# Moving conversions and a range check of the edge targets from VectorE to ScalarE in a graph block kernel

## The edit

ACT now converts the targets to f32 and casts their low bits to bf16, before it takes its first sums. DVE reads the bases straight from the integer targets. The centring of the targets on DVE moves from behind the last one-hots to behind the early statistics of the block `EARLY - 1`. ACT then makes two passes over the centred targets ahead of the last copy of counts. Each is a Relu of plus or minus the value less 31.5, with the sum taken by accumulation. The sum of the two excesses takes the place of the maximum, the minimum and their two small steps on DVE.

```diff
@@ -181,6 +182,7 @@
         lo_b, hi_b = (cut(EP // 2).bitcast(BF16).rearrange("p (q k g) -> p q k g", q=NQ, k=K8) for _ in range(2))
         X = cut(WH * K * P // 2).bitcast(BF16).rearrange("p (m g) -> p m g", g=P)
         junk = cut(CH * D // 2).bitcast(BF16).rearrange("p (k d) -> p k d", k=CH)
+        wide = junk.rearrange("p k d -> p (k d)")[:, 0:ET]
         G_f = G[:, :, :].rearrange("p k f -> p (k f)")
         ohd = G_f.rearrange("p (s v t) -> p s v t", s=2, v=NV)
         part_lo, part_hi = (G_f[:, 2 * ET * k:2 * ET * (k + 1)].bitcast(I32) for k in range(2))
@@ -1059,6 +1061,17 @@
             arena[:, 100 * k:100 * k + NT] for k in range(9))
         s_sum, s_dif, s_m2 = (arena[:, 900 + 100 * k:900 + 100 * k + (NCH - NCA) * CH] for k in range(3))
 
+
+        def whole(of):
+
+            n_ = (NQ - 1) * CG
+            yield (of[:, 0:n_ * K].rearrange("p (q g k) -> p q k g", q=NQ - 1, k=K), slice(0, NQ - 1), n_)
+            yield (of[:, n_ * K:NG * K].rearrange("p (q g k) -> p q k g", q=1, k=K), slice(NQ - 1, NQ), NG - n_)
+
+        def tail(of):
+            return of[:, NG * K:ET].unsqueeze(1).unsqueeze(3)
+
+        last_g = NG - (NQ - 1) * CG
 
         @block.sync
         def _(sp):
@@ -1231,6 +1244,7 @@
             pool.memset(ones[:, :], 1.0).then_inc(S["consts_made"], 1)
             pool.memset(ones_b[:, :], 1.0).then_inc(S["consts_made"], 1)
             pool.memset(lnb[:, :], 10 * math.log(2.0)).then_inc(S["consts_made"], 1)
+            pool.memset(edge_b[:, :], -(W - 1) / 2.0).then_inc(S["consts_made"], 1)
             pool.memset(xr[:, NT - 1, :], 0.0).then_inc(S["xpad"], 1)
 
             pool.wait_ge(S["sidx0"], 16)
@@ -1330,10 +1344,34 @@
                 nc.scalar.activation(tb[:, u % SLOTS, :, D:2 * D], rc[:, u % NRC, :, :],
                                      ACT.Copy).then_inc(S["t_mid"], 1)
 
+            def low_parts():
+
+                act.wait_ge(S["dst"], 16)
+                nc.scalar.activation(dst_f, dst_i, ACT.Copy).then_inc(S["dst_c"], 1)
+                act.wait_ge(S["deg_pad"], 4)
+                act.wait_ge(S["deg_part"], 1)
+                for of, at_, n_ in whole(part_lo):
+                    nc.scalar.activation(lo_b[:, at_, 0:K, 0:min(n_, CG)], of, ACT.Copy).then_inc(S["lo_c"], 1)
+                nc.scalar.activation(lo_b[:, NQ - 1:NQ, 0:TAILT, last_g:last_g + 1], tail(part_lo),
+                                     ACT.Copy).then_inc(S["lo_c"], 1)
+
+            def outside():
+
+                act.wait_ge(S["mid_c"], 2)
+                settle()
+                for n_, sign in enumerate((1.0, -1.0)):
+                    nc.scalar.activation(wide, dst_f, ACT.Relu, scale=sign, bias=edge_b[:, :],
+                                         accum_out=mx[:, n_:n_ + 1]).then_inc(S["out_c"], 1)
+                    act.wait_ge(S["out_c"], n_ + 1)
+
             act.preload_act_table_set("natural_log_exp_and_others")
+            act.wait_ge(S["consts_made"], 4)
+            low_parts()
             sums(0)
             squares(0)
             for q_ in range(NQ):
+                if q_ == NQ - 1:
+                    outside()
                 counts_out(q_)
                 c = 1 + q_ // 2
                 if c < 4:
@@ -1351,7 +1389,7 @@
                 n[0] += 1
 
             n = [0]
-            act.wait_ge(S["consts_made"], 3)
+            act.wait_ge(S["consts_made"], 4)
             act.wait_ge(S["deg_c"], 1)
             guess(deg[:, :], a_gd)
             act.wait_ge(S["cols"], 4)
@@ -1447,8 +1485,7 @@
             dve.wait_ge(S["deg_pad"], 4)
             step = chain("base_f")
             dve.wait_ge(S["dst"], 16)
-            step(V.tensor_copy(dst_f, dst_i))
-            step(V.tensor_copy(base_f, dst_f[0:1, 0:ET:K]))
+            step(V.tensor_copy(base_f, dst_i[0:1, 0:ET:K]))
             step(V.tensor_copy(base_i[:, :], base_f))
             step(V.tensor_scalar(high_t, base_i[:, :], LB.bit_length() - 1, None, ALU.logical_shift_right))
             step(V.tensor_copy(high_f[:, 0:NG + 1], high_t))
@@ -1456,19 +1493,6 @@
             part = chain("deg_part")
             part(V.tensor_scalar(part_lo, dst_i, LB - 1, None, ALU.bitwise_and))
             part(V.tensor_scalar(part_hi, dst_i, LB.bit_length() - 1, None, ALU.logical_shift_right))
-            def whole(of):
-
-                n_ = (NQ - 1) * CG
-                yield (of[:, 0:n_ * K].rearrange("p (q g k) -> p q k g", q=NQ - 1, k=K), slice(0, NQ - 1), n_)
-                yield (of[:, n_ * K:NG * K].rearrange("p (q g k) -> p q k g", q=1, k=K), slice(NQ - 1, NQ), NG - n_)
-
-            def tail(of):
-                return of[:, NG * K:ET].unsqueeze(1).unsqueeze(3)
-
-            last_g = NG - (NQ - 1) * CG
-            for of, at_, n_ in whole(part_lo):
-                part(V.tensor_copy(lo_b[:, at_, 0:K, 0:min(n_, CG)], of))
-            part(V.tensor_copy(lo_b[:, NQ - 1:NQ, 0:TAILT, last_g:last_g + 1], tail(part_lo)))
             dve.wait_ge(S["base_b"], 4)
             highs = pb[6][:, 0:NG + 1]
             for (of, at_, n_), q_ in zip(whole(part_hi), (NQ - 1, 1)):
@@ -1478,11 +1502,12 @@
                                          [P, q_, K, n_ // q_]), ALU.subtract))
             part(V.tensor_scalar(hi_b[:, NQ - 1:NQ, 0:TAILT, last_g:last_g + 1], tail(part_hi), highs[:, NG:NG + 1], None,
                                  ALU.subtract))
+            dve.wait_ge(S["lo_c"], 3)
             dve.wait_ge(S["const"], 64)
             V.tensor_copy(iota_w[:, :], iota[:, 0:W]).then_inc(S["iota_w"], 1)
             V.tensor_copy(ident_b[:, :], ident[:, :]).then_inc(S["iota_w"], 1)
             dve.wait_ge(S["iota_w"], 2)
-            dve.wait_ge(S["consts_made"], 3)
+            dve.wait_ge(S["consts_made"], 4)
             def onehots(q_):
 
                 wait(dve, S["deg_ps"], (q_ - 1) * NBK)
@@ -1496,10 +1521,24 @@
                 for k in range(CH):
                     V.bn_stats(bns[:, (c - NCA) * CH + k, :], xr[:, c * CH + k, :]).then_inc(S["bn"], 1)
 
+            def centred():
+
+                mid = chain("mid_c")
+                dve.wait_ge(S["dst_c"], 1)
+                mid(V.scalar_tensor_tensor(dst_f[:, 0:NG * K].rearrange("p (g k) -> p g k", k=K),
+                                           dst_f[:, 0:NG * K].rearrange("p (g k) -> p g k", k=K), -half,
+                                           bases[:, 0:NG].unsqueeze(2).to_broadcast([P, NG, K]), ALU.add, ALU.subtract))
+                mid(V.tensor_scalar(dst_f[:, NG * K:ET], dst_f[:, NG * K:ET], -half, bases[:, NG:NG + 1], ALU.add,
+                                    ALU.subtract))
+
+            bases = pb[7][:, 0:NG + 1]
+            half = (W - 1) / 2.0
             for q_ in range(NQ):
                 onehots(q_)
                 if 1 <= q_ <= EARLY:
                     stats(NCA + q_ - 1)
+                if q_ == EARLY - 1:
+                    centred()
 
             dve.wait_ge(S["sidx0"], 16)
             V.tensor_scalar(s_i, sidx[:, 0:NSE], P - 1, None, ALU.bitwise_and).then_inc(S["s_lo"], 1)
@@ -1524,13 +1563,6 @@
 
             n_range = [0]
             step = chain("range", n_range)
-            bases = pb[7][:, 0:NG + 1]
-            half = (W - 1) / 2.0
-            step(V.scalar_tensor_tensor(dst_f[:, 0:NG * K].rearrange("p (g k) -> p g k", k=K),
-                                        dst_f[:, 0:NG * K].rearrange("p (g k) -> p g k", k=K), -half,
-                                        bases[:, 0:NG].unsqueeze(2).to_broadcast([P, NG, K]), ALU.add, ALU.subtract))
-            step(V.tensor_scalar(dst_f[:, NG * K:ET], dst_f[:, NG * K:ET], -half, bases[:, NG:NG + 1], ALU.add,
-                                 ALU.subtract))
             step(V.tensor_scalar(dloc[:, :], dst_f, half, None, ALU.add))
             for c in range(NCA + EARLY, NCH):
                 stats(c)
@@ -1556,10 +1588,8 @@
 
             windows()
             step = chain("range", n_range)
-            step(V.tensor_reduce(mx[:, 0:1], dst_f, AX, ALU.max))
-            step(V.tensor_reduce(mx[:, 1:2], dst_f, AX, ALU.min))
-            step(V.tensor_scalar(mx[:, 1:2], mx[:, 1:2], -1.0, -half, ALU.mult, ALU.add))
-            step(V.tensor_scalar(mx[:, 2:3], mx[:, 0:1], -half, mx[:, 1:2], ALU.add, ALU.max))
+            dve.wait_ge(S["out_c"], 2)
+            step(V.tensor_tensor(mx[:, 2:3], mx[:, 0:1], mx[:, 1:2], ALU.add))
             for first, end in LATER:
                 step(V.tensor_scalar(lim[:, first:end], lim[:, first:end], 2.0 * P, None, ALU.add))
             step(V.tensor_tensor(lim, lim, base_f, ALU.subtract))
```

More of the change, by code:

```diff
@@ L163, in build @@
         lnb = sb("lnb", [P, 1])
+        edge_b = sb("edge_b", [P, 1])
         rsum, rneg, rsq = (sb(n, [P, CH]) for n in ("rsum", "rneg", "rsq"))
@@ L257, in build @@
         S = {n: sem("s_" + n) for n in (
-            "iota_w deg_c colg const weights dst xpad ast base_f base_b range range_v range_t flag flag_c "
```

(7 more changed lines are left out.)

## The program it belongs to

```python
# x: (12500, 256); src, dst: (212500,), sorted by dst
xn = _layernorm(x)
# _L0_gnn_ref(xn, ...)
H = l2_normalize_rows(xn)
XW = H @ W_gcn
deg = segment_sum(ones_like(dst), dst, num_segments=n)
dinv = rsqrt(maximum(deg, 1e-30))
norm = dinv[src] * dinv[dst]
z_local = segment_sum(XW[src] * norm[:, None], dst, num_segments=n) + b_gcn
z_global = beta / n * (H @ (H.T @ H) @ W_V)
gnn = l2_normalize_rows(relu(z_local + z_global))
x = x + gnn + _L0_mix_ref(xn)        # linear attention, 8 heads
x = x + _L0_ffn_ref(_layernorm(x))   # shared and expert networks
```

## Where the time went without the edit

| | before |
|---|---|
| time, median of 3 runs | 2327.52 us (2324.06 to 2329.95) |
| the profiled execution: time, span | 2320.91 us, 2318.7 us |
| busy PE / DVE / ACT / POOL | 1911.2 / 1393.9 / 949.2 / 1652.6 us |
| granted TensorE clock, mean | 0.953 |
| chain that ended last | POOL 40%, PE 23%, issue 19%, DMA 9%, DVE 6%, ACT 1% |
| ACT, one pass of 128x512 f32 (L477), mean | 597 ns |

### Its profile

How to read it: one execution, slowest core, us unless ns; L and a number is a source line. 1 busy time by engine, 2 the same in 40 slices (tenths; PEclk the granted TensorE clock), 3 DMA queues, 4 the chain that set the end, 5 groups by cost and what they waited for, 6 DMA issues and landing times.

```text
span 2318.7 us, 51414 instructions
## 1 busy us (share of the span) xinstructions
PE 1911.2 (82%) x16790; PEld 1378.1 (59%) x16790; DVE 1393.9 (60%) x4852; ACT 949.2 (41%) x2520; POOL 1652.6 (71%) x1693
## 2 busy tenths in 40 slices
PE   4007988889889998857989899999989999898777
PEld 4004665666556665545666666666667666666555
DVE  9796655555465555434656566666666566665544
ACT  6673444444344444312434343434434344343323
POOL 7747777767777777777777777777777777777760
PEclk9999999999999999978999999999999999999989
DMA  9796666666666665655656565566566666665650
GB/s 317 262 370 205 195 187 177 190 182 189 179 174 187 190 186 167 186 167 161 177 170 174 171 178 172 163 174 180 167 173 172 174 173 178 173 173 171 174 162 15
DMA packets 186395, 425.38 MB, mean 183 GB/s; under 512 B 36323, under 2 KB 102926, under 8 KB 186110
## 3 DMA queue, kind: packets, MB, share of 16 engines
q0 software_dynamic: 107072, 331.26, 49.9%
q1 hardware_dynamic: 79038, 90.56, 12.0%
HBM read 380.41 MB, written 41.28 MB: 182 GB/s over the span
## 4 chain that ended last, share of the span: by engine, by line
POOL 40%; PE 23%; issue 19%; DMA 9%; DVE 6%; ACT 1%; SPq 1%; DVEq 0%; POOLq 0%; ACTq 0%
POOL G L295 40%; DMA G<-table,sidx 6%; PE bank L314 5%; PE bank L469 4%; PE bank L782 4%; DMA table<-G 2%; PE bank L650 1%; SPq L1073 1%; PE bank L405 1%; PE bank L515 1%; PE bank L901 1%; PE bank L933 1%; DMA zT<-in_x 1%; PE bank L908 1%; PE bank L771 1%
## 5 line engine op out<-in xcount | busy, mean ns | idle before, releaser
L295 POOL DMA_INDIRECT G<-table,sidx x1591 | 1541.7, 969 | 561.6 <-issue 517.0
L314 PE MATMUL bank<-oh,G 128*128 128x64 bf16 x9546 | 346.9, 200 | 223.4 <-DMA G<-table,sidx 208.5
L314 PEld LDWEIGHTS bank<-oh,G 128*128 128x128 bf16 x9546 | 327.2, 102 | 270.6 <-issue 139.6
L469 PE MATMUL bank<-wkv,arena 128*128 128x512 f32 x784 | 371.2, 618 | 0.0
L782 PE MATMUL bank<-arena,w 128*128 128x256 f32 x1176 | 290.6, 400 | 0.0
L782 PEld LDWEIGHTS bank<-arena,w 128*128 128x128 f32 x1176 | 231.0, 200 | 57.9 <-issue 24.8
L469 PEld LDWEIGHTS bank<-wkv,arena 128*128 128x128 f32 x784 | 150.9, 204 | 151.5 <-issue 151.5
L791 ACT ACTIVATE arena<-bank,hb 128x256 f32<-128x256 f32 x294 | 122.9, 469 | 274.0 <-PE bank L782 273.8
L495 DVE TENSOR_REDUCE arena<-arena 128x16 f32<-128x1024 f32 x98 | 119.4, 1218 | 178.4 <-ACT arena L480 178.4
L650 PE MATMUL bank<-mp,arena 128*128 128x512 f32 x392 | 188.8, 605 | 0.0
L301 DVE TENSOR_TENSOR oh<-dloc,iota_w 128x448 bf16<-128x448 bf16 x228 | 141.3, 620 | 11.7 <-issue 11.6
(11 more groups left out here) (261 smaller groups left out, 3020.7 us busy)
## 6 DMA issues: line engine op xcount, KB each, us to landing
G<-table,sidx POOLq DMA_INDIRECT x1591
arena<-in_x SPq DMA_DIRECT2D x194, 128.0 KB, 3.3
table<-G SPq DMA_DIRECT2D x49, 384.0 KB, 5.1
out_rows<-arena SPq DMA_DIRECT2D x97, 128.0 KB
zT<-in_x SPq DMA_DIRECT2D x13, 896.0 KB, 14.4
arena<-stash SPq DMA_DIRECT2D x10, 896.0 KB, 5.9
stash<-w POOLq DMA_DIRECT2D x23, 384.0 KB, 5.9
arena<-srow SPq DMA_DIRECT2D x10, 448.0 KB, 4.6
```

The costliest lines, as they stand in the source:

```text
L295: pool.indirect_dma_start(G[:, s * K + j, :], None, table, bass.IndirectOffsetOnAxis(ap=sidx[:, n:n + 1], axis=0)).then_inc(S[f"gat{s}"], 16)
L314: last = nc.tensor.matmul(AGG[s][:, c, :], G[:, s * K + j, o_:o_ + P], oh[:, s, j, :], start=(j == 0 and part == 0 and c == 0), stop=(j == ...
L469: last = nc.tensor.matmul(pb[bank][:, :], ttk[:, s, c, :], wkv[:, c, half * INNER:(half + 1) * INNER], start=(c == 0), stop=(c == 1))
```

## A guess before measuring

DVE was taken to set the pace ahead of the table stage, DMA engines from its middle on. 6.2 us at the degrees, 5.5 at the first table write, 4 kept: 2323.5 us, range 2318.5 to 2328.5 us.

## Measured

Change in run time: -0.36%.

The changed kernel takes 2320.18 us (median of 10 runs, 2314.52 to 2325.24) against 2327.80 us for the kernel before, run beside it (median of 10, 2324.06 to 2332.86). The ratio is 0.9964 with a 95% interval of 0.9953 to 0.9975. That is 8.4 us less (0.0036 x 2327.8), between 5.8 and 10.9 us.

The account below looks back on a forecast made before the run.

Parts of the forecast that it names:

- The case given 0.77: Whole kernel: a time within 0.3% of before, chance 0.77, against 0.19 for faster and 0.04 for slower.
- The lead ahead of x: DVE ahead of the sixth early statistics block: about 3.4 us from conversion and casts, spent in a longer wait.
- The prediction's count: DVE behind the wait for x: centring (2.1 us) and reductions (4.1 us together) gone, degrees reached 6.2 us earlier.
- ACT's slack: ACT's 6.2 us wait for the degrees, used up by the added work: 5.5 us at the first table write.
- The table stage: Between first table write and gathers: half of a lead lost where transfers bind, 4 of 5.5 us kept.
- the chain of gathers: Behind the table stage: it should carry the 4 us lead to the end.
- The way to a slower kernel: ACT's passes and casts, some 8 us, delay counts and last statistics in full: table 2 us late, 2330 us.

Follow-up runs that it names:

- the second run of the whole change: The changed kernel, unaltered, compared again with the kernel before on another chip: ratio 0.9961 (0.9950 to 0.9972), 9.1 us less.

## Review

### Why the prediction was right in direction and range, and too small in its size

**The main cause.** DVE's opening part, which ends with the flag of the range check, sets when the stage that writes the table can start. The change ends that part 6.66 us earlier (flag at 69.24 us, before 75.90), POOL's first gather of table rows starts 5.31 us earlier, and the kernel is 8.4 us faster (ratio 0.9964, 0.9953 to 0.9975). With three reductions, 5.8 us, put back on DVE and all else of the change kept, the gain fell to 1.2 us (3.7 less to 1.4 more), while the whole change beside it gained 9.1 us (6.5 to 11.6). So the gain is the shorter path on DVE. Why it is 8.4 us at the end and not the 5.31 us of the first gather stays open (see The end).

**The direction and the range.** The prediction was 4 us less, 2323.5 us, with 2318.5 to 2328.5 us as its range. The time, 2320.18 us, lies in it, because the range reaches 5 us to either side: the gain was twice the forecast. Of the 4.4 us that were missing, 1.3 us are seen at the first gather (5.31 us earlier, where 4 were forecast). The other 3.1 us are not seen there. The case given 0.77, a change within 0.3%, is not the one measured: -0.36%, and -0.39% in a second comparison.

**The lead ahead of x is spent there: right, with a remainder.** The prediction had the casts' 3.4 us lost in the wait for a transfer of x. With the casts alone on ACT the one-hots started 3.0 us earlier, DVE then waited 2.40 us for x, and the first gather came 0.46 us earlier; x itself had landed 0.98 us earlier than in the trace of before. But the time in front of x was not worthless. In the whole change the centring, 1.86 us and 0.37 us, fills it. With the casts back on DVE and the rest of the change kept, the centring delayed the block that waits for x by 2.1 us, and the flag came only 3.58 us earlier. The prediction's count, centring and reductions gone from behind the wait, gave 6.2 us at the degrees. From the start of the block that waits for x to the flag, 5.90 us were saved, and 5.92 us in a second execution. The start of that block does the rest: it came 0.76 us earlier in the first execution, without a wait for x, which makes 6.66 us at the flag, and 0.63 us later in the second, after waits for x of 1.66 us, which makes 5.29 us.

**ACT's slack: right that it is used up, wrong that it costs.** The prediction took off 0.7 us because ACT's wait of 6.2 us for the degrees would be gone. It shrank to 0.28 us and DVE still ended last. In a second execution of the changed kernel ACT had no wait left and came to the degrees some 0.1 us after DVE had them, but the first table pass still followed the flag by 8.33 us, against 8.44 us before. So the lead at the first table pass was 6.33 and 5.40 us, nearly the flag's 6.66 in the one and all of its 5.29 us in the other. A pass over 1,661 targets took 1.67 to 1.70 us and 0.19 us for its sum, where some 2 us were estimated. The Trainium skill (ScalarE: Activation LUTs, What ACT_TABLE_LOAD costs) gives 280 ns and 0.833 ns an element for an instruction with a bias operand, an estimate of 1.66 us here; the trace agrees. The same page of the Trainium skill (Rules for kernel authors) would leave relu, max and min to VectorE, as up to about 3 times faster in bf16. The targets here are f32, and no run shows the bf16 case. DVE took 1.88 us for each of its reductions, so neither engine is much cheaper here, and the one that does not end last is the better place.

**The table stage: the step that failed.** The prediction let the table stage keep only 4 of 5.5 us, since transfers with the DMA engines full (share 1.03 at 95 to 105 us) would give back half. Measured, the stage kept 5.31 of 6.33 us, and 5.24 of 5.40 us in a second execution. A delay of 15.60 us at the first table pass, made with eight more reductions in the kernel before, left 13.38 us at the first gather. With parts of the change alone, 2.47 of 2.60 us (no passes on ACT) and 3.32 of 3.50 us (casts back on DVE) came through. So 84 to 97% pass in these runs, not 4 of 5.5, which is 73%. The exception is small: with three reductions put back on DVE, a lead of 0.90 us at the table pass became 0.35 us of delay, so a microsecond can come or go in one execution.

The traces show what the prediction had wrong in the step: transfers do not pace the stage to its end. In the kernel before, the DMA share is 1.04 at 145 to 155 us. At 155 to 165 us POOL's copies to the stash are over, the share is 0.90, and DVE is busy for 9.85 us of 10 and ACT for 9.56. With the eight more reductions, DVE and ACT are busy for all 10 us at 160 to 170 us, at a share of 0.78. The prediction's own words, that all of a lead is kept where the engines set the pace, fit that end. That this is why so much of the lead passes is argued from the rows and not shown by a run of its own.

**The end.** That the chain of gathers carries the lead to the end held as far as the times can tell: over seven comparisons the time moves by 1.03 us for each microsecond at the first gather, a slope that leans on the one large delay. That leaves the 8.4 us larger than the 5.31 us of the trace. The other kernels against the same trace show a like difference of 1.5 to 3.4 us, also the one that holds nothing of the change (10.5 us more for 13.38 us). That speaks against a second gain of the change, but each of these differences is no larger than about the uncertainty of its time, so it is not shown. Single traces can't decide it: from the first gather to the end, eight executions took from 2135.9 to 2156.3 us. The profiled execution of before, 6.9 us under its kernel's median, may be the reason; that stays open.

**The way to a slower kernel.** If ACT's passes and casts had delayed the counts and the last statistics in full, the table would have started 2 us late. They did not: the last statistics on ACT ended at 70.71 us, where they had ended at 71.50 us before the change. The passes stand where ACT had waited 2.67 us for the last counts.

### What to carry to other kernels

In an opening part that a later transfer cuts in two, look at each side by itself: work taken off in front of the wait is worth only what can be moved there from behind it, here a centring of 2.2 us. Work taken off behind the wait counted nearly in full here (5.9 of 6.2 us), as the engine that took it over had a wait just there. Do not discount a lead only because the next stage has busy transfers: see what paces that stage at its end, delay it on purpose and read how much of the delay comes out.

### What was not expected of the hardware

- The transfer of x that DVE waits for landed at 48.93 us before, at 47.95 us with the casts alone and at 49.56 us in the second run of the whole change: 1.6 us of spread over single executions of three kernels whose loads of x are the same. A lead of less than that at such a wait can't be read from one trace.
- ACT's conversion of 1,661 targets in a row took 1.59 us, but the cast of 1,568 low bits that also reorders them took most of 3.30 us (with a small one of 91 columns), where DVE took 2.08 us for the same two. By the 186 ns and 0.833 ns an element of the Trainium skill (ScalarE: Activation LUTs, What ACT_TABLE_LOAD costs) the two would take an estimated 1.75 us together. The trace agrees for the plain conversion (estimate 1.57 us) and not for the reordering one; the measurement decides. It cost nothing here: DVE's next wait for it, ahead of the first one-hots, showed no idle time.
- Two profiled executions can end in the opposite order of their kernels. The lead of 5.31 us at the first gather had turned into 3.09 us of delay at the last one, while ten runs of each kernel differ by 8.4 us the other way.
